# Expert tiles and the counting of picks as stages of one common list, with a first list of ten tiles

## The chip, the cores and the metric

One Trainium2 chip, and of it one core. The metric is the time of one execution on the device in microseconds (us), as the median over several runs. All numbers in the kernel are float32.

## The reference

Eight batches of 256 tokens with 256 features go through two layers. Layer 0 has an attention with a Gaussian bias, a cross attention and an attention whose output is scaled by a router; layer 1 has a retention, a block of two attentions with a feed-forward part, and last a mixture of eight experts. The last part is what the change is about, cut to its core:

```
x = x + _L0_attn_ref(_layernorm(x), ...)        # kernel: layer 1
x = x + _L0_xattn_ref(_layernorm(x), ctx, ...)  # layer 2
x = x + _L0_ffn_ref(_layernorm(x), ...)         # layer 3
x = x + _L1_attn_ref(_layernorm(x), ...)        # layer 4
x = x + _L1_xattn_ref(_layernorm(x), ctx, ...)  # layer 5
x = x + _L1_ffn_ref(_layernorm(x), ...)         # layer 6, the experts:

probs = softmax(einsum('bsd,ed->bse', x, router_w))
token_probs, probs_idx = top_k(probs, 2)                       # two of eight experts a token
y = gelu(einsum('bsd,fd->bsf', x, wgw) + wgb)                  # per expert, F = 1024
h = y * (einsum('bsd,fd->bsf', x, w1w) + w1b)
out = einsum('bsf,df->bsd', h, w2w) + w2b
acc = acc + out * g[..., None]                                 # g: the token's gate for this expert
```

## The kernel before

The kernel has two parts, one behind the other. `sequence_layers` runs layers 1 to 5 and the router for all eight batches. Its work is cut into stages (`score`, `key`, `weigh`, `close` and so on), and one hand-made table, `PLACES`, gives each stage of each batch a place in a list (`LIST`). Every engine goes through the same list and does its own share of each stage, in that order, and waits on semaphores for the others. Three batches are in flight at a time, in three slots (batch b uses slot b % 3, so batches 5, 6 and 7 use slots 2, 0 and 1). A PSUM tile of four banks, `quad`, holds the scores; four single banks go round for all other products. Towards the end of the list only batch 7's layer 5 is left: `score5`, `attend5`, `turn5`, `hidden5`, `close` 5, `norm5`, each of which needs the one before, and then `turn` 6 and `logits6`, the router. `logits6` and `choice6` find a batch's two experts a token and their gates (`pick`), which SyncE stores to device memory.

`experts` is the second part and begins when the first has ended on all engines. It loads all picks (L1800), and VectorE counts them: how many tokens each expert has up to each token, how many tiles of 128 tokens each expert needs, and where each pick falls. One-hot rows for each of the 32 groups of picks (L1986, L1987) and a product for each of them (L1823) make the list of the tokens of every tile. There are always 39 tiles (`TILES`), those of one expert in a row. GpSimd gathers each tile's weights by an indirect transfer (L2048) into one of three buffers (`BUFS`), and leaves the transfer out when the buffer holds that expert already; it gathers the tile's tokens (L2044) and scatters its results to `y_rows` (L2065). TensorE turns a tile's tokens (L1838), multiplies with the gate and up weights (L1853: 32 products, two instructions each) and, one tile later, with the down weights (L1864: 8 products). ScalarE applies the gelu (L1885), VectorE multiplies (L2009) and adds the bias (L2020). The eight PSUM banks go round over a tile's six uses. When VectorE has finished y of tile j-1, GpSimd issues the weights of tile j+2, then tokens, then the scatter of tile j-1. At the end SyncE and ScalarE load the rows of each token's two results, and VectorE adds them with the gates (L2030, L2035).

Of the kernel before, what the change touches and what calls it, by code (L numbers as in the profile page):

```python
# [33 lines left out]


PLACES = [
    ("clear", 0, 0, 4, 58, 314, 498, 642, 805, 963), ("open", 0, 1, 39, 61, 315, 499, 643, 806, 964),
    ("apply", 1, 2, 44, 74, 319, 505, 645, 810, 967), ("turn", 1, 5, 48, 80, 325, 509, 651, 813, 971),
# [5 lines left out]
    ("score", 1, 16, 86, 202, 360, 545, 681, 835, 1003), ("peak", 0, 17, 88, 203, 358, 544, 688, 841, 998),  # L44
    ("score", 2, 18, 93, 218, 368, 549, 710, 871, 1019), ("value1", 0, 19, 67, 140, 366, 555, 703, 869, 1013),
    ("key", 0, 20, 90, 210, 374, 557, 695, 864, 1010), ("peak", 1, 21, 94, 208, 376, 554, 699, 847, 1015),
    ("score", 3, 22, 97, 231, 385, 567, 720, 886, 1034), ("peak", 2, 23, 102, 227, 390, 556, 724, 885, 1043),
    ("weigh", 0, 24, 99, 229, 392, 561, 717, 876, 1041), ("key", 1, 25, 100, 228, 389, 560, 716, 879, 1022),
    ("keys2", 0, 26, 119, 268, 410, 565, 777, 918, 1056), ("key", 2, 27, 105, 238, 396, 562, 728, 893, 1046),
    ("peak", 3, 28, 106, 241, 395, 573, 726, 892, 1048), ("out", 0, 29, 111, 235, 404, 571, 729, 882, 1058),  # L50
    ("weigh", 1, 30, 108, 233, 400, 570, 721, 889, 1051), ("key", 3, 31, 110, 246, 402, 577, 740, 898, 1055),
    ("out", 1, 32, 113, 236, 408, 576, 735, 894, 1059), ("weigh", 2, 33, 112, 251, 407, 575, 730, 902, 1062),
    ("weigh", 3, 34, 116, 253, 413, 590, 747, 905, 1065), ("out", 2, 35, 118, 254, 416, 578, 742, 906, 1067),
    ("out", 3, 36, 120, 257, 420, 595, 751, 907, 1068), ("heads", 1, 37, 123, 263, 425, 598, 755, 911, 1072),
    ("close", 1, 38, 128, 266, 438, 602, 757, 919, 1078), ("apply", 2, 40, 130, 274, 443, 603, 761, 922, 1081),
# [64 lines left out]

ONCE = [("combine", 1, 3), ("combine", 5, 43)]


def listed():
# [7 lines left out]
def stages():  # L132
    return LIST

# [2062 lines left out]
```

## Time and profile before

| | |
|---|---|
| median of 3 runs | 1756.63 us (1746.05 to 1759.89) |
| profiled execution, its own time | 1750.37 us |
| span of the profiled execution | 1748.8 us |
| TensorE busy | 1546.1 us, 88% of the span |
| VectorE busy | 1000.3 us, 57% |
| ScalarE, GpSimd busy | 550.2 us (31%), 404.6 us (23%) |
| moved by all transfers | 120.40 MB |

The rows are read like this. PE is TensorE's products, PEld its weight loads, DVE VectorE, ACT ScalarE, POOL GpSimd, SP SyncE. Busy time counts the instructions that the trace records on an engine. A row of the order of time names the line, the operation, what is written and what is read, and how often; behind it, in brackets, stands how long the engine was idle before and what it waited for. PEclk is the granted TensorE clock as a share of full speed.

### The profile page before, as it was taken

The numbers are of one execution on the slowest core, as the hardware profiler recorded it, in microseconds if no ns is written. First come the engines' busy times: TensorE is split into PE (matmuls) and PEld (weight loads), VectorE is DVE, ScalarE is ACT, GpSimd is POOL, SyncE is SP. The second block draws the span as 40 slices with busy tenths as digits, with TensorE's granted clock in tenths as the row PEclk, the third lists the DMA queues.
The fourth block names the chain that finished last, engine by engine and source line by source line (L and its number), as shares of the span: only waits on it lengthen the run. The fifth ranks groups of instructions, "written<-read, shape, count | busy, mean of one in ns | idle before, by whom it ended". The sixth has DMA issues, their size and how long they took to land. (4 is left out here: it accounts for less than half of the span.)

```text
span 1748.8 us, 31528 instructions
## 1 busy us (share of the span) xinstructions
PE 1546.1 (88%) x12602; PEld 1210.2 (69%) x12602; DVE 1000.3 (57%) x2234; ACT 550.2 (31%) x1025; POOL 404.6 (23%) x421
## 2 busy tenths in 40 slices
PE   4889999899899999999999998875499999999994
PEld 4566666667676666776666765654498889888993
DVE  2355777687867777787777778766622222222224
ACT  2335344334234334434433432210022212212220
POOL 1111231222222123123122222331122222222220
PEclk9999999899999999999999999888599999999997
DMA  7000000000000000000000000000526554556514
GB/s 315 1 1 2 1 1 7 19 1 1 25 2 1 25 1 2 13 13 1 7 19 2 1 1 1 13 0 19 220 96 250 216 205 161 221 213 244 219 56 154
DMA packets 30864, 120.40 MB, mean 69 GB/s; under 512 B 7105, under 2 KB 23617, under 8 KB 26753
## 3 DMA queue, kind: packets, MB, share of 16 engines
q0 software_dynamic: 9360, 89.08, 13.1%
q1 hardware_dynamic: 17888, 16.69, 2.9%
q10 hardware_dynamic: 3472, 12.63, 1.8%
q8 instruction: 102, 1.67, 0.4%
q14 instruction: 42, 0.34, 0.1%
HBM read 156.21 MB, written 11.44 MB: 96 GB/s over the span
## 5 line engine op out<-in xcount | busy, mean ns | idle before, releaser
L1853 PE MATMUL e_bank<-e_x_T,e_weights 128*128 128x128 f32 x2496 | 291.1, 278 | 25.8 <-issue 24.9
L1853 PEld LDWEIGHTS e_bank<-e_x_T,e_weights 128*128 128x128 f32 x2496 | 287.8, 194 | 34.1 <-issue 31.6
L433 PE MATMUL bank<-weights,normed_T 128*128 128x256 f32 (+2 forms) x832 | 235.8, 425 | 15.4 <-ACT normed_T L1366 8.2
L928 DVE TENSOR_REDUCE row_max_slots<-quad 128x8 f32<-128x2048 f32 x96 | 219.8, 2289 | 49.4 <-PE quad L489 47.4
L2009 DVE SCALAR_TENSOR_TENSOR e_hidden<-e_bank,e_weights,e_gelu 128x128 f32<-128x128 f32 x312 | 87.9, 344 | 260.2 <-PE e_bank L1853 260.2
L1384 ACT ACTIVATE probs_T<-quad 128x2048 f32<-128x2048 f32 x96 | 180.2, 1877 | 137.9 <-PE quad L511 137.9
L433 PEld LDWEIGHTS bank<-weights,normed_T 128*128 128x128 f32 x832 | 154.6, 202 | 65.4 <-issue 33.1
L1885 ACT ACTIVATE e_gelu<-e_bank,e_weights 128x128 f32<-128x128 f32 x312 | 89.0, 368 | 311.3 <-PE e_bank L1853 311.3
L1569 POOL TENSOR_SCALAR ln_rstd<-ln_mean_var 128x2 f32<-128x2 f32 x72 | 18.1, 252 | 643.0 <-DVE ln_mean_var L873 642.9
L1864 PE MATMUL e_bank<-e_weights,e_hidden 128*128 128x256 f32 x624 | 141.0, 379 | 0.0
L489 PE MATMUL quad<-keys_T,queries_T 32*128 32x256 f32 x1536 | 115.0, 415 | 23.2 <-DVE row_max_slots L928 11.1
L1864 PEld LDWEIGHTS e_bank<-e_weights,e_hidden 128*128 128x128 f32 x624 | 115.6, 190 | 14.1
L511 PE MATMUL quad<-queries_T,keys_T 32*128 32x256 f32 x1536 | 111.4, 404 | 8.6 <-ACT probs_T L1384 5.9
L2048 POOL DMA_INDIRECT e_weights<-in_experts,e_weight_rows x39 | 40.8, 1047 | 325.5 <-DVE e_y L2020 304.5
L527 PE MATMUL bank<-probs_T,values 128*32 128x256 f32 x1536 | 106.8, 398 | 3.5 <-ACT probs_T L1384 3.5
L489 PEld LDWEIGHTS quad<-keys_T,queries_T 32*128 32x128 f32 x1536 | 72.2, 191 | 53.2 <-issue 17.2
L511 PEld LDWEIGHTS quad<-queries_T,keys_T 32*128 32x128 f32 x1536 | 71.1, 186 | 35.7 <-issue 32.2
L527 PEld LDWEIGHTS bank<-probs_T,values 128*32 128x32 f32 x1536 | 41.7, 112 | 45.6 <-issue 29.6
L1391 ACT ACTIVATE head_sums_T<-bank 128x256 f32<-128x256 f32 x96 | 36.7, 383 | 111.6 <-PE bank L527 108.1
L2020 DVE TENSOR_TENSOR e_y<-e_bank,e_weights 128x256 f32<-128x256 f32 x39 | 16.6, 425 | 96.4 <-PE e_bank L1864 96.4
L444 PE MATMUL bank<-constants,normed 128*128 128x128 f32 x320 | 53.0, 292 | 18.1 <-DVE normed L878 10.3
L1153 DVE TENSOR_TENSOR retained_T<-quad,constants 128x1536 f32<-128x1536 f32 x32 | 56.2, 1755 | 17.7 <-PE quad L718 16.9
(256 smaller groups left out, 2360.5 us busy)
## 6 DMA issues: line engine op xcount, KB each, us to landing
residual<-in_x SPq DMA_DIRECT2D x8, 256.0 KB, 2.9
context_T<-in_ctx_t SPq DMA_DIRECT2D x8, 256.0 KB, 2.7
weights<-in_w ACTq DMA_DIRECT2D x1, 2048.0 KB, 24.7
x_res<-residual SPq DMA_DIRECT2D x8, 256.0 KB, 2.1
x_norm<-normed SPq DMA_DIRECT2D x8, 256.0 KB, 3.0
e_acc<-x_res SPq DMA_DIRECT2D x1, 2048.0 KB, 10.3
e_y_of_token<-y_rows SPq DMA_DIRECT2D x8, 256.0 KB, 6.8
e_y_of_token<-y_rows ACTq DMA_DIRECT2D x8, 256.0 KB, 7.7
```

The source lines that it names most:

```text
L433: mm = nc.tensor.matmul(out, lhs(i, k), rhs(i, k), start=(k == 0), stop=(k == n - 1))
L444: tr = nc.tensor.transpose(bank[:, k * SEQ + j * P:k * SEQ + (j + 1) * P], src(j, k), ident)
L489: mm = nc.tensor.matmul(quad[:, h, j * SEQ:(j + 1) * SEQ], qs[s][a:a + SLOT, g, j * P:(j + 1) * P], kT[s][a:a + SLOT, g, :], start=True, s ...
L511: mm = nc.tensor.matmul(quad[:, h, k * SEQ:(k + 1) * SEQ], kT[s][a:a + SLOT, g, k * P:(k + 1) * P], qs[s][a:a + SLOT, g, :], start=True, s ...
L527: mm = nc.tensor.matmul(bank[h * SLOT:(h + 1) * SLOT, 0:SEQ], V[s][:, k, g * HP + h, 1:1 + SLOT], Pt[at % 2][:, h, k * SEQ:(k + 1) * SEQ], ...
L928: nc.vector.tensor_reduce(out, src, AX.X, ALU.max, negate=True).then_inc(max_ready, 1)
L1153: nc.vector.tensor_tensor(kept[:, :, :], quad[:, :, 0:QK], c("keep").unsqueeze(1).to_broadcast([P, HP, QK]), ALU.mult).then_inc(kept_ready, 1)
L1384: nc.scalar.activation(Pt[at % 2][:, :, :], quad[:, :, :], ACT.Exp).then_inc(exp_done, 1)
L1853: mm = nc.tensor.matmul(bank[:, i * TILE:(i + 1) * TILE], w(j % BUFS, name, F)[:, k, f * P:(f + 1) * P], xT[j % 2][:, k, :], start=(k == 0 ...
L1864: mm = nc.tensor.matmul(bank[:, t * DM:(t + 1) * DM], hid[n % 2][:, f, t * P:(t + 1) * P], w(n % BUFS, "wd", DM)[:, f, :], start=(f == 0), ...
L1885: nc.scalar.activation(gel[at % GELS][:, :], banks.get("wg", j, f // PAIR)[:, f % PAIR * TILE:(f % PAIR + 1) * TILE], ACT.Gelu, bias=w(j % ...
L2009: nc.vector.scalar_tensor_tensor(hid[j % 2][:, f, :], banks.get("wu", j, f // PAIR)[:, up:up + TILE], w(j % BUFS, "bu")[:, f:f + 1], gel[a ...
```

## The change

Both parts become one, `all_layers`, with one list. Stages of the experts are added to the list: `count` (three parts a batch), `plan` (two lists), `fetch` (the first loads), `tokens`, `up` (two halves a tile) and `down`.

- A batch's picks are counted in its own stages, while later batches' layers run: part 0 and part 1 on VectorE, with two products of 16 columns between them, and four products of one-hots behind part 1, added on VectorE in part 2. `picks` stay on chip.
- `plan` 1 makes a list of ten tiles (`FIRST_TILES`) from the full tiles of batches 0 to 5; `plan` 2 makes the other 29 tiles when all batches are counted. The number of tiles stays 39. The tiles of an expert no longer all stand in a row, since the second list comes back to the experts of the first.
- The tiles' data lie on what the layers no longer use: the weights of layers 1 to 3, slots 0 and 2, the probabilities; so the first weights are loaded when batch 7 has left layer 3, the second when batch 6 is through.
- The tiles use `quad` as four single banks that go round, where they had eight; `up` comes in two halves with `down` of the tile before between them or behind them.
- `PLACES` is a new table throughout, and so the order of the layers' stages differs in many places.

The core of the diff:

```
+FIRST_TILES = 10
+TILES_OF = {1: (0, FIRST_TILES), 2: (FIRST_TILES, TILES)}
 PLACES = [
...
+    ("count", 0, 320, 500, 656, 815, 980, 1287, 1321, 1346), ("count", 1, 329, 518, 663, 821, 984, 1294, 1326, 1350),
+    ("count", 2, 356, 558, 768, 917, 1073, 1303, 1333, 1356)]
+ONCE = [
+    ("combine", 0, 1, 2), ("combine", 0, 5, 15), ("plan", 1, 0, 1304), ("plan", 1, 1, 1307), ("fetch", 0, 0, 1310),
...
+        ew = [first_area[:, 0:EXPERTN], slot_areas[:, 0:EXPERTN], probs_area[:, 0:EXPERTN]]
+        tile_banks = Banks([quad[:, i, :] for i in range(HP)], [sem(f"quad{i}_full") for i in range(HP)],
+                           [sem(f"quad{i}_empty") for i in range(HP)], [0, 1, 2, 3])
...
         @block.tensor
+            def count(b, part):
...
+                if part == 1:
+                    bank = begin("n", b)
+                    pe.wait_ge(either_ready, b + 1)
...
+                    for i in range(2):
+                        mm = nc.tensor.matmul(bank[:, i * TT * E:(i + 1) * TT * E], c("keep")[:, i * P:(i + 1) * P], either, start=True, stop=True)
...
+                else:
+                    bank = begin("vt", b)
+                    for n in range(TT * TOPK):
+                        pe.wait_ge(hots_ready, b * TT * TOPK + n + 1)
+                        mm = nc.tensor.matmul(bank[:, 0:P], hots[:, (2 * n + 1) * P:(2 * n + 2) * P], hots[:, 2 * n * P:(2 * n + 1) * P],
+                                              start=(n == 0), stop=(n == TT * TOPK - 1))
...
+            def up(j, g):
+                if g == 0:
+                    pe.wait_ge(*tile_banks.drained("xT", j))
+                    pe.wait_ge(w_loaded[j % BUFS], 16 * (j // BUFS + 1))
+                for name in ("wg", "wu"):
+                    bank = tile_begin(name, j, g)
...
+            def down(j, _):
+                bank = tile_begin("y", j)
+                pe.wait_ge(gel_used, FT * (j + 1))
...
-            turn_tokens(0)
-            for j in range(TILES + 1):
...
         @block.vector
+            def count(b, part):
...
+                past = hots[:, 0:TT * TOPK * (P - 1)].rearrange("p (n v) -> p n v", n=TT * TOPK)
+                shape = [P, TT * TOPK, P - 1]
+                step(nc.vector.tensor_tensor(past, spot.unsqueeze(2).to_broadcast(shape), number[:, 0:P - 1].unsqueeze(1).to_broadcast(shape),
+                                             ALU.is_ge))
+                settle()
+                step(nc.vector.tensor_reduce(tile, past, AX.X, ALU.add))
...
+                for n in range(TT * TOPK):
+                    step(nc.vector.tensor_scalar(hots[:, 2 * n * P:(2 * n + 1) * P], number, spot[:, n:n + 1], None, ALU.is_equal))
+                    nc.vector.tensor_scalar(hots[:, (2 * n + 1) * P:(2 * n + 2) * P], number, tile[:, n:n + 1], code[:, n:n + 1],
+                                            ALU.is_equal, ALU.mult).then_inc(hots_ready, 1)
...
-            for n in range(TOPK * TT_ALL):
-                if n >= 4:
-                    dve.wait_ge(hot_used, n - 3)
...
         @block.gpsimd
+            def fetch(n, _):
...
+                if n == 0:
...
+                    pool.wait_ge(places_listed, 1)
+                    for j in range(XBUFS):
+                        load_tokens(j)
+                elif n == 1:
+                    pool.wait_ge(*banks.filled("o", last, 3))
+                    pool.wait_ge(*banks.drained("k", last, 3, 1))
+                    load_weights(0)
+                elif n == 2:
+                    for s in (0, 2):
+                        pool.wait_ge(x_stored[s], 16 * slot_uses(s))
+                        pool.wait_ge(xn_stored[s], 16 * slot_uses(s))
+                    pool.wait_ge(gate_done, last)
+                    pool.wait_ge(*banks.filled("lg", last - 1, 6))
+                    load_weights(1)
+                else:
+                    for name in ("k", "qs"):
+                        pool.wait_ge(*banks.filled(name, last, 4, 1))
+                    load_weights(2)
...
+            def down(j, _):
+                pool.wait_ge(y_ready, j + 1)
+                if j + BUFS < TILES:
+                    if j + BUFS == FIRST_TILES:
+                        pool.wait_ge(weights_listed, 2)
+                    load_weights(j + BUFS)
...
-                if j >= 1:
-                    pool.wait_ge(y_ready, j)
-                at = AHEAD + j
-                if at < TILES:
-                    load_weights(at % BUFS, w_index[:, at:at + 1])
...
```

The order on TensorE where the layers end and the tiles begin, before. L444 turns tokens, L433 is a product of the layers (128x8: the router; the last two of 128x256: batch 7's hidden and second feed-forward product), L1818 and L1823 make the list, L1838, L1853 and L1864 are a tile's tokens, up and down products.

```order
L444 MATMUL bank<-constants,normed 128x128 x8
L433 MATMUL bank<-weights,normed_T 128x8 x4
L433 MATMUL bank<-keys_T,weights 128x256 x4
L433 MATMUL bank<-weights,keys_T 128x256 x4
L444 MATMUL bank<-constants,normed 128x128 x4
L433 MATMUL bank<-weights,normed_T 128x8 x4
L235 UNCONDITIONAL_BRANCH
L1813 UNCONDITIONAL_BRANCH
L1818 MATMUL e_bank<-e_either_choice,e_constants 128x128
L1818 MATMUL e_bank<-e_either_choice,e_ones 128x128
L1823 MATMUL e_bank<-e_one_hot_half,e_one_hot_row 128x41 x32
L1838 MATMUL e_bank<-e_constants,e_x 128x128 x2
```

The same place on TensorE in the changed kernel. L556 and L545 are the layers' turning and products (slot_1 is batch 7), L962 and L968 the counting's products, L995 a tile's tokens, L1007 its up products, into `quad`.

```order
L927 MATMUL bank3<-slot_1 128x257 x2
L545 MATMUL bank0<-weights5,slots_0_and_2 128x8 x4
L556 MATMUL bank1<-constants,slot_1 128x128 x4
L995 MATMUL quad<-constants,slots_0_and_2 128x128 x4
L545 MATMUL bank2<-slot_1,weights5 128x256 x4
L962 MATMUL bank3<-counting_notes,constants 128x16 x2
L545 MATMUL bank0<-weights5,slot_1 128x256 x4
L1007 MATMUL quad<-slots_0_and_2,weights_1_to_3 128x128 x32
L968 MATMUL bank1<-one_hots_of_batch 128x128 x4
L995 MATMUL quad<-constants,slots_0_and_2 128x128 x2
L1007 MATMUL quad<-slots_0_and_2 128x128 x16
L1015 MATMUL quad<-weights_1_to_3,heads_T_and_row_max_slots 128x256 x8
```

The tokens of tiles 0 and 1 stand ahead of batch 7's hidden product, and tile 0's up products right behind batch 7's second feed-forward product; batch 7's last turning and router come behind tile 1.

On VectorE, in the layer 5 of batches 6 and 7, before: hidden values of batch 6 (L1280, L1287), then batch 7's values and its scores (L1195 to L1232).

```order
L1280 TENSOR_SCALAR queries_T0<-bank2,weights5 128x256 x2
L1287 SCALAR_TENSOR_TENSOR keys_T0<-queries_T0 128x512
L1195 COPY values1<-bank1 128x2x256
L1226 TENSOR_TENSOR queries_T1<-bank2,constants 128x384
L1228 TENSOR_REDUCE row_max1<-queries_T1 128x1
L1229 TENSOR_REDUCE row_max1<-queries_T1 128x1
```

The same place in the changed kernel. L1460 and L1467 are batch 6's hidden values, L1528 and the lines behind it the counting of batch 5.

```order
L1460 TENSOR_SCALAR slots_0_and_2<-bank0,weights5 128x256 x2
L1467 SCALAR_TENSOR_TENSOR slots_0_and_2<-slots_0_and_2 128x512
L1528 TENSOR_TENSOR counts_before<-bank1,counts_before 128x8
L1530 TENSOR_TENSOR counting_notes<-bank1,counts_before 128x16
L1532 TENSOR_TENSOR counts_before<-bank1,counts_before 128x8
L1534 TENSOR_TENSOR counting_notes<-counting_notes 128x2x8 x2
L1538 TENSOR_REDUCE counting_notes<-counting_notes 128x4
L1540 TENSOR_SCALAR counting_notes<-counting_notes 128x4
L1542 TENSOR_SCALAR counting_notes<-counting_notes 128x4
L1546 TENSOR_TENSOR one_hots_of_batch<-counting_notes,plan 128x508
L1549 TENSOR_REDUCE counting_notes<-one_hots_of_batch 128x4
```

Batch 5's counting, with eight one-hots behind the last row shown, now stands between batch 6's hidden values and batch 7's values and scores.

## Rows read from the trace of the kernel before

**Rows 1.** The page: span, TensorE's busy time, granted clock in 40 slices.
```profile
span 1748.8 us, 31528 instructions
PE 1546.1 (88%) x12602; PEld 1210.2 (69%) x12602; DVE 1000.3 (57%) x2234; ACT 550.2 (31%) x1025; POOL 404.6 (23%) x421
PEclk9999999899999999999999999888599999999997
```
**Rows 2.** Windows: stretch, length, busy time by engine, clock, transfer share, GB/s.
```profile
core 0: us, PE busy (x) PEld busy (x) DVE busy (x) ACT busy (x) POOL busy (x), PEclk, DMA share, GB/s
100.00:1140.00 1040.00, 973.49 (x8532) 689.76 (x8530) 765.20 (x1510) 401.17 (x598) 257.52 (x260) 0.96 0.02 7
1140.00:1232.00 92.00, 57.65 (x297) 45.54 (x289) 55.38 (x155) 12.87 (x23) 17.96 (x22) 0.80 0.04 12
1232.00:1267.30 35.30, 15.76 (x70) 14.95 (x70) 24.82 (x107) 0.40 (x2) 6.14 (x6) 0.50 0.70 262
1267.30:1720.30 453.00, 427.64 (x3181) 405.94 (x3182) 103.64 (x349) 104.79 (x351) 109.67 (x110) 0.99 0.47 182
1720.30:1748.80 28.50, 3.45 (x16) 2.68 (x15) 14.94 (x34) 0.00 (x0) 1.94 (x2) 0.63 0.68 230
1164.40:1213.90 49.50, 36.09 (x154) 28.96 (x154) 28.88 (x95) 6.79 (x13) 7.92 (x15) 0.86 0.04 12
1312.00:1320.00 8.00, 8.00 (x60) 7.50 (x58) 2.25 (x8) 1.94 (x7) 1.96 (x2) 1.00 0.99 391
```
**Rows 3.** TensorE in order of time at the seam: start, length, line.
```profile
1213.88 1.99 PE L433 MATMUL bank<-weights,keys_T 128*128 128x256 f32 x8 [1.78 <-DVE keys_T L1287]
1224.04 1.09 PE L444 MATMUL bank<-constants,normed 128*128 128x128 f32 x4 [8.16 <-DVE normed L878]
1225.90 1.85 PE L433 MATMUL bank<-weights,normed_T 128*128 128x8 f32 x8 [0.78 <-ACT normed_T L1366]
...
1248.33 13.87 PE L1823 MATMUL e_bank<-e_one_hot_half,e_one_hot_row 128*128 128x41 f32 x64 [11.43 <-DVE e_one_hot_half L1987]
...
1267.32 2.91 PE L1853 MATMUL e_bank<-e_x_T,e_weights 128*128 128x128 f32 x12 [0.47 <-ACT e_x_T L1874]
```
**Rows 4.** Chain of waits in the experts: start, length, what.
```profile
1411.05 3.46 PE e_bank L1864 x16
...
1425.33 3.88 issue
1429.20 9.01 PE e_bank L1853 x64
...
1653.58 7.14 PE e_bank L1853 x64
1660.95 3.46 PE e_bank L1864 x16
1664.40 1.78 issue
1666.18 7.38 PE e_bank L1853 x64
```
**Rows 5.** TensorE's waits from 1240 us to the end: in all, times, longest.
```profile
PE e_bank L1853 <- issue: 24.9, 18, 3.9
```
**Rows 6.** The tile weights: issues (ns min/median/max), and landings.
```profile
L2048 POOL DMA_INDIRECT e_weights<-in_experts,e_weight_rows x39: 1005/1022/1757, 1243.5 to 1700.1; - x39
...
DMA to landing us min/median/max: 2.1/11.0/18.4
```
**Rows 7.** The page: GpSimd's transfer queue.
```profile
q0 software_dynamic: 9360, 89.08, 13.1%
```
**Rows 8.** VectorE in order of time: prices by size.
```profile
1153.39 0.69 DVE L1237 TENSOR_TENSOR queries_T<-bank,row_max 128x512 f32<-128x512 f32 x1
...
1239.70 0.16 DVE L1941 TENSOR_TENSOR e_tile_ends<-e_tile_ends 128x7 f32<-128x7 f32 x1
...
1247.77 0.29 DVE L1986 TENSOR_SCALAR e_one_hot_row<-e_constants,e_places_row 128x128 f32<-128x128 f32 x1
...
1260.73 0.30 DVE L1987 TENSOR_SCALAR e_one_hot_half<-e_constants,e_places_half 128x41 f32<-128x41 f32 x1
```
**Rows 9.** The page's groups: VectorE on a tile's up products.
```profile
L2009 DVE SCALAR_TENSOR_TENSOR e_hidden<-e_bank,e_weights,e_gelu 128x128 f32<-128x128 f32 x312 | 87.9, 344 | 260.2 <-PE e_bank L1853 260.2
```

More of the change, by code:

```diff
@@ L140 @@
-KEY_USES = [(b, int(name[4]) if name != "place4" else 4) for name, b, n in stages() if name in ("keys1", "keys2", "keys3") or (name, n) == ("place4", 0)]
-def layer_of(i):
-    return i // PT4 + 1, i % PT4
 LN_EPS, HEAD_EPS, X_EPS = 1e-5, 1e-5, 1e-3
@@ L188 @@
 EXPERT, EXPERTN = packing([("wg", KT * F), ("wu", KT * F), ("wd", FT * DM), ("bg", FT), ("bu", FT), ("b2", DM)])
-PLAN, PLANN = packing([("ident", P), ("before", P), ("number", P), ("edge", LISTED * HALVES), ("code", TOPK * TT_ALL),
-                       ("count", TOK // TILE), ("row", 1), ("spare", LISTED * HALVES)])
+PLAN, PLANN = packing([("number", P), ("code", TT_ALL * TOPK), ("row", 1), ("spare", 1), ("first", E)])
+NOTES, NOTESN = packing([("chosen", TT * TOPK * E), ("either", TT * E), ("before", TT * E), ("places", 12)])
@@ L416, in xb_number @@
             return 5 * (b // SLOTS) + m
+        plan_ = sb("plan", [P, PLANN])
+        code_T = sb("codes_by_expert_and_tile", [P, P])
+        note_ = sb("counting_notes", [P, NOTESN])
+        hots = sb("one_hots_of_batch", [P, 2 * TT * TOPK * P])
+        counted = sb("counts_before", [P, TT, E])
+        quota = sb("tiles_in_first_list", [P, E + 1])
+        expert = sb("tile_experts", [P, TILES])
+        w_index, x_index, y_index = [sb(f"{name}_rows", [P, TILES], U32) for name in ("weight", "token", "result")]
@@ new lines, in list_, with tile_begin @@
+            def list_(i, part):
+                if part == 0:
+                    return
+                n = TILES_OF[i][1] - TILES_OF[i][0]
+                bank = begin("list", i)
+                pe.wait_ge(chosen_ready, i)
+                pe.wait_ge(codes_ready, BATCH - 2 if i == 1 else BATCH)
+                nc.tensor.matmul(bank[:, 0:n], code_T[:, :], notes[i][:, SELECT[0]:SELECT[0] + n], start=True, stop=True)\
+                    .then_inc(*banks.fills("list", i))
+            def tile_begin(*key):
+                bank = tile_banks.take(*key)
+                if tile_banks.reused(*key):
+                    pe.wait_ge(*tile_banks.free(*key))
+                elif tile_banks.turn == 1:
+                    pe.wait_ge(exp_done, len(ORDER))
+                    pe.wait_ge(kept_ready, BATCH * PT4)
+                return bank
@@ new lines, in down @@
+            def down(j, _):
+                bank = tile_begin("y", j)
+                pe.wait_ge(gel_used, FT * (j + 1))
+                for f in range(FT):
+                    mm = nc.tensor.matmul(bank[:, 0:DM], hid[j % 2][f // PAIR][:, f % PAIR, :], ew_(j, "wd", DM)[:, f, :],
+                                          start=(f == 0), stop=(f == FT - 1))
+                mm.then_inc(*tile_banks.fills("y", j))
+            mine = dict(count=count, plan=list_, tokens=turn_tokens, up=up, down=down,
+                        score=score, peak=peak, key=key, weigh=weigh, out=out_, heads=heads, turn=turn, close=close, combine=combine, query1=query(1),
@@ L1322, in _ @@
+            mine = dict(count=count, plan=plan_list, up=up, down=down,
+                        score=score, peak=peak, out=out_, open=open_, apply=apply, close=close, key1=key1, mean1=mean1, coefs1=coefs1,
                         combine=combine, value1=value1, value2=value2, query3=query3, factor3=factor3, value3=value3, scale3=scale3,
```

836 lines of the change are left out of this document (425 added, 411 removed), and 84 rows, old and new, of the table PLACES.

## The prediction

> **What bounds the kernel now.** I read the page first, then the windows by stage, the order of TensorE's work at the seam, and the chain of waits through the experts. The page [rows 1] shows TensorE busy for 88% of the span, with a dent in the granted clock at about 70% of it. The windows [rows 2] say where the other 12% lies. In the layers (100 to 1140 us) TensorE is busy 973.5 of 1040 us, so 66.5 us are idle. From 1140 to 1232 us, where only the last batches run, it is busy 57.7 of 92; from 1232 to 1267.3 us, where the picks are counted, 15.8 of 35.3 at a granted clock of 0.50 of full, the lower of the two levels (1.2 GHz); in the experts (1267.3 to 1720.3 us) 427.6 of 453; and 28.5 us at the end are mostly transfers and the sum on VectorE.
>
> The seam is the hole. TensorE's last large product of the layers (batch 7's second feed-forward product, the later 8 instructions of the row at 1213.88) ends at 1215.9 us, the first expert product begins at 1267.3 [rows 3]: 51.4 us, in which it does only small work for the layers, 1.09 us of transposes and 1.85 us of router logits, and the one-hot products of the list (13.87 us that wait for VectorE).
>
> In the experts a tile without a wait takes 10.82 us: from 1653.58 to 1664.40 in the chain, 7.14 us of up products, 0.23 us of transposes, 3.46 us of down products [rows 4]. 39 such tiles are 422.0 us, the stretch has 453.0. The 31.0 us more are pauses like the 1.78 and 3.88 us there, and up products that run slower (9.01 us) behind a long pause. The trace has no releaser for the pauses (24.9 us "issue" in all [rows 5]); they stand before up products, each about 12.6 us after the down product that frees the buffer (1653.58 to 1666.18), in one case 14.7 us (1414.51 to 1429.20), so they are the wait for weights. A load lands 11.0 us after its issue in the median [rows 6].
>
> **The change part by part.** The sum is made against the profiled execution, 1750.4 us (span 1748.8); the median of the runs shown is 1756.6, 6.2 above it, within their spread (1746.1 to 1759.9), so I add nothing for that.
>
> *The hole, -51.4 us.* Tile 0's up product now stands on TensorE right behind batch 7's second feed-forward product. The list of those tiles needs batches 0 to 5 only.
>
> *What is put on VectorE ahead of it, +6.* A batch's counting is some 13 instructions on 8 to 16 numbers at about 0.2 us from start to start (0.16 us each [rows 8]), two on 508 numbers at 0.69, four pairs of one-hots at 0.42 a pair (32 pairs between 1247.77 and 1261.03; the first and the last row are shown) and one addition at 0.3: 2.6 + 1.4 + 1.7 + 0.3 = 6.0 us. Ahead of batch 7's hidden product now stand batch 5's counting (6.0), the first list (about 30 small instructions, 6.2) and the start of batch 6's (0.6): 12.8 us. From 1164.4 to 1213.9 us VectorE is idle 20.6 of 49.5 us [rows 2], so the bounds are 0 and 12.8. I take 6: half of the idle time lies where batch 7's own chain waits for TensorE, and work put there delays nothing; the first list lies where the chain needs VectorE itself.
>
> *The weights of tiles 0 to 2, 0.* The four token loads and the first weights are issued when the first list is done, about 13 us before tile 0's turn; at 1.02 us an issue [rows 6] and 11.0 us to land the first weights come about as late as tile 0 can start. The next two go out when batch 6's gates are done, one tile before they are wanted. A late landing here costs a few us; it is in the term for stalls. One rule speaks against issuing here. The issues of the trace take 1.02 us in the median and 1.76 at most [rows 6]; the longest one ran beside VectorE's counting. The Trainium skill (SBUF — State Buffer, section "SBUF: two separate sides") says that GpSimd cannot write the descriptors of its own transfers while certain VectorE instructions hold the port that both share, so that such transfers seem blocked. By the rows' median the seven issues cost nothing on the path; by the rule, with the longest issue for each, they would cost 7 x 0.74 = 5 us and the sum would be 1700.
>
> *The layers, +9.* The counting of batches 0 to 4 is 30 us more on VectorE, and on TensorE six products a batch, 12 instructions of 0.11 (64 in 7.14 us [rows 4]) to 0.23 us (8 in 1.85 [rows 3]): 1.3 to 2.8, say 1.8, so 9 us. TensorE is the engine without room here, so I charge its 9. VectorE has 275 idle us of 1040 [rows 2]; each count stands in two or three pieces, and behind the long piece TensorE has several products that need nothing of VectorE. The bounds are 0 (all in the 66.5 idle us) and 9 + 30 = 39. The table also moves other stages; I put that at 0, and 15 either way into the range.
>
> *The tiles, -31.0 + 6.* Loads become more. The 89.08 MB of GpSimd's queue [rows 7] are 24 loads of 3.285 MB (6416 numbers on 128 partitions) and 78 transfers of 0.131 MB; counting the reference's picks for its inputs, the old list (five, four or six tiles an expert in a row, three buffers) gives 24 too. The first list holds 3, 3, 2 and 2 tiles of experts 0 to 3 and the second returns to them, so tiles 0 to 21 load each and the sum is 31. But a load also gets more time: it is issued when tile j's y is done and wanted by tile j+3, and between lie now three half up products (half of 7.14 each) and a down product, 3 x 3.57 + 3.46 = 14.2 us, where it was one tile, 10.8. That covers the usual 12.6 us, and the 14.7 all but 0.5. The transfers keep up: during a load the queue moves 391 GB/s over 8 us with its ramp [rows 2], so 3.55 MB a tile take about 9 of 10.8 us. So the 31.0 go, and I put 6 back for first tiles, VectorE's 6 us bursts of counting batches 6 and 7, and the second list. Bounds: 0 and 40 (31 loads at today's 31.0/24 = 1.3 us).
>
> *Work that is left behind the start, +5.6.* Batch 7's transposes and logits (2.9 us [rows 3]), and the products that count batches 6 and 7 (2.7).
>
> *End, 0*: same transfers, same sums.
>
> Sum: 1750.4 - 51.4 + 6 + 9 - 31.0 + 6 + 5.6 = 1694.6, so **1695 us**.
>
> **The rivals.**
> *Counting on the path (0.13).* If every burst of five counts holds TensorE, because the score buffer waits for VectorE's maximum, the layers cost 39 instead of 9: 1725 us. For it: VectorE is 74% busy there. Against: the places between products that don't need it.
> *Weights wait as before (0.10).* 31 loads at 1.3 us: 40 instead of 6, 1729 us. For it: 22 loads in a row, where now two of five tiles skip theirs. Against: 3.4 us more time for each.
> *Four PSUM banks instead of eight (0.05).* TensorE would wait for a drained bank. VectorE's four instructions on a bank are 1.4 us (344 ns each [rows 9]) and at least one other half product of 3.57 us lies between a bank's filling and its next turn. Were that eaten and 1 us lost a tile, 1734 us.
> *Slower than before (0.05): loads that land late.* The longest landing is 18.4 us [rows 6]. Were that usual with 22 loads in a row, tokens and y rows in the same queue, each load would be 7.4 us later, 1.6 of which (14.2 - 12.6) are covered: 31 x 5.8 = 180 us, so 1869 us. It decides from 2.0 us of waiting a load ((1750 - 1689)/31), a landing at 14.6 us. Against: the rate above.
> *The change doesn't do what it says (0.05).* Tile 0 is held behind a wait in GpSimd's or TensorE's queue until batch 7 is through, and the layers and tiles give back the rest: 1745 us.
>
> **How the numbers follow.** The forecast has 0.62, with a range of its own of 1678 to 1712. Adding the counting on the path (1725) and the waiting weights (1729) gives 0.85 of the cases; the bounds of the layers' term below (9 less, and the table's 15 less) reach 1671. So 1672 to 1732. A measurement of this kernel tells about 1% from no change, 17.6 us. Faster by more than that, below 1739: the first four cases, 0.90, less 0.05 for two of them coming together: 0.85. Slower, above 1774: 0.05 and 0.01 for others, 0.06. The rest is 0.09.
>
> **What would show it.** Right: the first expert product near 1231 us (1215.9 + 6 + 9) instead of 1267.3, with no idle stretch over 5 us behind it; granted clock at 1.0 from there on; 39 tiles in about 430 us, with 112 MB in GpSimd's queue (31 loads). Wrong: TensorE's waits for weights above 15 us in sum; the last score of the layers more than 20 us later; a token transpose that waits for its transfer ahead of batch 7's hidden product.

## The result, and the profile after

The changed kernel takes **1660.6 us** (median of 4 runs, 1656.6 to 1669.7) where the kernel before, timed beside it, takes 1751.3. The ratio is 0.949 with a 95% interval from 0.944 to 0.954, so it is 81 to 99 us faster. The forecast was 1695, with a range from 1672 to 1732: the direction is right, the gain is 91 us where 55 was forecast, and the time lies below the range.

The page of the changed kernel, the lines that answer to [rows 1] and [rows 7]:

```profile
span 1661.1 us, 31741 instructions
PE 1521.1 (92%) x12634; PEld 1195.6 (72%) x12634; DVE 1025.3 (62%) x2370; ACT 551.9 (33%) x1027; POOL 405.5 (24%) x421
PEclk9999999999999999999999999999899999999997
q0 software_dynamic: 9360, 112.07, 17.3%
```

The dent in the granted clock has shrunk from four slices (8885) to one (8), TensorE is busy for 92% of the span instead of 88%, and GpSimd's queue moves the 112 MB of 31 loads. The windows by stage (stretch, length, busy time by engine, clock, transfer share, GB/s; compare [rows 2]):

```profile
core 0: us, PE busy (x) PEld busy (x) DVE busy (x) ACT busy (x) POOL busy (x), PEclk, DMA share, GB/s
100.00:1120.00 1020.00, 959.63 (x8510) 682.99 (x8509) 779.72 (x1611) 398.88 (x592) 257.22 (x257) 0.98 0.02 7
1120.00:1209.38 89.38, 67.70 (x399) 52.15 (x398) 70.72 (x209) 14.60 (x27) 25.17 (x28) 0.89 0.18 64
1209.38:1632.00 422.62, 422.15 (x3214) 405.67 (x3213) 125.14 (x441) 106.67 (x353) 109.90 (x112) 1.00 0.67 260
1632.00:1661.10 29.10, 3.56 (x17) 2.79 (x15) 14.95 (x34) 0.00 (x0) 1.94 (x2) 0.62 0.67 226
```

From the first expert product on, TensorE is idle for 0.5 of 422.6 us, at the full clock. The same engine in order of time at the seam, in answer to [rows 3] (start, length, line):

```profile
1207.55 1.99 PE L545 MATMUL bank<-weights,slot 128*128 128x256 f32 x8 [1.42 <-DVE slot L1467]
1209.38 7.31 PE L1007 MATMUL quad<-slots_and,weights_to 128*128 128x128 f32 x64
1216.52 1.06 PE L968 MATMUL bank<-one_hots_of_batch 128*128 128x128 f32 x8
...
1235.48 0.60 PE L556 MATMUL bank<-constants,slot 128*128 128x128 f32 x4
...
1239.49 0.96 PE L545 MATMUL bank<-weights,slot 128*128 128x8 f32 x8
```

Line 545 at 1207.55 is batch 7's second feed-forward product, line 1007 the first expert product; it follows without a gap. The products that count batch 6 (line 968) and batch 7's transposes and logits (lines 556 and 545) now lie behind it, between the tiles.

Three stretches add up to the forecast and to the profiled execution's own time, 1662.9 us (the last product of the kernel before ends 3.45 us behind 1720.3, the last window of [rows 2]; of the changed one 3.56 us behind 1632.0):

| stretch | before | forecast | measured |
|---|---|---|---|
| to the first expert product | 1267.3 | 1215.9 + 6 + 9 = 1230.9 | 1209.4 |
| from it to the end of the last product | 456.4 | 456.4 - 31.0 + 6 + 5.6 = 437.0 | 426.2 |
| from there to the end, and around the span | 26.7 | 26.7 | 27.3 |
| sum | 1750.4 | 1694.6 | 1662.9 |

So 21.5 us of the miss lie ahead of the first expert product and 10.8 in the tiles.

### The profile page after: what moved, and what is told of

The parts are those of the page before. It is cut to its first block, busy times and chain, and to the rows that moved or that the text cites. A ratio compares the mean times of both kernels' runs of the same rounds, so it can differ in the third digit from the quotient of the medians.

```text
span 1661.1 us, 31741 instructions
## 1 busy us (share of the span) xinstructions
PE 1521.1 (92%) x12634; PEld 1195.6 (72%) x12634; DVE 1025.3 (62%) x2370; ACT 551.9 (33%) x1027; POOL 405.5 (24%) x421
## 4 chain that ended last, share of the span: by engine, by line
PE 58%; DVE 8%; issue 2%; ACT 1%; POOL 1%; DMA 1%; DVEq 0%; ACTq 0%; POOLq 0%
PE quad L1007 17%; PE bank L545 14%; PE quad L1015 8%; PE quad L623 3%; PE quad L601 3%; PE bank L639 2%; PE bank L556 2%; DVE eads_T_and_row_max_slots L1108 2%; PE quad L830 1%; PE bank L845 1%; PE bank L927 1%; PE bank L611 1%; PE bank L715 1%; DVE weights L1681 1%; PE bank L648 1%
## 5 line engine op out<-in xcount | busy, mean ns | idle before, releaser
L1108 DVE TENSOR_REDUCE eads_T_and_row_max_slots<-quad 128x8 f32<-128x2048 f32 x96 | 219.8, 2290 | 42.3 <-PE quad L601 38.3
L1752 ACT ACTIVATE nd_slots_and_head_sums_T<-quad 128x2048 f32<-128x2048 f32 x96 | 180.3, 1878 | 124.4 <-PE quad L623 124.0
L545 PE MATMUL bank<-weights,slots_and 128*128 128x256 f32 (+2 forms) x400 | 109.7, 415 | 4.7 <-ACT slots_and L1734 3.8
L1007 PE MATMUL quad<-slots_and,weights_to 128*128 128x128 f32 x832 | 97.2, 275 | 0.5 <-ACT slots_and L1905 0.5
L1007 PE MATMUL quad<-slots_and 128*128 128x128 f32 x832 | 97.1, 275 | 0.0
L1007 PE MATMUL quad<-slots_and,nd_slots_and_head_sums_T 128*128 128x128 f32 x832 | 97.0, 275 | 0.0
L1007 PEld LDWEIGHTS quad<-slots_and,weights_to 128*128 128x128 f32 x832 | 95.5, 192 | 1.1 <-ACT slots_and L1905 0.7
L1007 PEld LDWEIGHTS quad<-slots_and 128*128 128x128 f32 x832 | 95.7, 192 | 0.5
L1007 PEld LDWEIGHTS quad<-slots_and,nd_slots_and_head_sums_T 128*128 128x128 f32 x832 | 95.5, 192 | 0.4
L545 PE MATMUL bank<-weights_to,slots_and 128*128 128x256 f32 x360 | 90.3, 395 | 3.5 <-ACT slots_and L1734 2.8
L545 PEld LDWEIGHTS bank<-weights,slots_and 128*128 128x128 f32 x400 | 70.0, 190 | 29.7 <-issue 19.8
L601 PE MATMUL quad<-slots_and 32*128 32x256 f32 x960 | 70.1, 406 | 10.4 <-DVE eads_T_and_row_max_slots L1108 6.0
L623 PE MATMUL quad<-slots_and 32*128 32x256 f32 x960 | 69.9, 405 | 10.5 <-DVE eads_T_and_row_max_slots L1108 6.6
L545 PEld LDWEIGHTS bank<-weights_to,slots_and 128*128 128x128 f32 x360 | 67.2, 196 | 17.0 <-issue 5.2
L545 PE MATMUL bank<-weights,slot 128*128 128x256 f32 (+2 forms) x240 | 67.3, 421 | 4.6 <-ACT slot L1734 2.2
```

Source lines behind the costliest of these rows:

```text
L545: mm = nc.tensor.matmul(out, lhs(i, k), rhs(i, k), start=(k == 0), stop=(k == n - 1))
L601: mm = nc.tensor.matmul(quad[:, h, j * SEQ:(j + 1) * SEQ], qs[s][a:a + SLOT, g, j * P:(j + 1) * P], kT[s][a:a + SLOT, g, :], start=True, s ...
L623: mm = nc.tensor.matmul(quad[:, h, k * SEQ:(k + 1) * SEQ], kT[s][a:a + SLOT, g, k * P:(k + 1) * P], qs[s][a:a + SLOT, g, :], start=True, s ...
L1007: mm = nc.tensor.matmul(bank[:, i * TILE:(i + 1) * TILE], ew_(j, name, F)[:, k, f * P:(f + 1) * P], xT[j % 2][:, k, :], start=(k == 0), st ...
L1108: nc.vector.tensor_reduce(out, src, AX.X, ALU.max, negate=True).then_inc(max_ready, 1)
L1752: nc.scalar.activation(Pt[at % 2][:, :, :], quad[:, :, :], ACT.Exp).then_inc(exp_done, 1)
```

## The experiments

The layers of two traces can be laid side by side at one mark: the start of their last softmax score, the last product of line 511 before and of line 623 after. In TensorE's order of time (start, length, line), in the kernel before and in the changed one:

```profile
1095.04 1.60 PE L511 MATMUL quad<-queries_T,keys_T 32*128 32x256 f32 x16
```
```profile
1087.49 1.15 PE L623 MATMUL quad<-slot 32*128 32x256 f32 x16 [0.71 <-ACT nd_slots_and_head_sums_T L1752]
```

The mark is 7.5 us earlier after the change, though 60 products on TensorE and 115 instructions on VectorE more stand ahead of it. All runs by this mark (in the modified kernels the lines have other numbers; the products are the same ones):

| run | order of the layers' stages | counting of batches 0 to 4 | last softmax score | first expert product | from it to the end of the last product | time: ratio to before (95% interval) |
|---|---|---|---|---|---|---|
| before | old | behind the layers | 1095.0 | 1267.3 | 456.4 | 1 |
| e1 | old | behind the layers | 1094.8 | 1267.7 | 454.3 | one run |
| e2 | new | behind the layers | 1085.0 | 1260.1 | 460.7 | 0.992 (0.989 to 0.996) |
| e3 | old | among them, after as many stages | 1115.3 | 1243.6 | 425.9 | 0.974 (0.969 to 0.979) |
| e9 | old | among them, behind the same stages as after | 1121.6 | 1252.4 | 426.0 | 0.971 (0.968 to 0.975) |
| e8 | new | among them, behind the same stages as e3 | 1101.0 | 1222.6 | 425.4 | 0.955 (0.952 to 0.959) |
| e4 | new | in one piece behind them | 1085.0 | 1253.6 | 427.1 | 0.969 (0.965 to 0.974) |
| after | new | among them | 1087.5 | 1209.4 | 426.2 | 0.949 (0.944 to 0.954) |
| e5 | as after, tiles behind all layers | as after | 1087.4 | 1225.8 | 425.8 | 0.957 (0.952 to 0.961) |
| e6 | as after, loads issued later | as after | 1080.8 | 1201.9 | 450.2 | 0.964 (0.959 to 0.968) |
| e7 | as after, 39 loads | as after | 1082.5 | 1204.1 | 426.1 | 0.948 (0.945 to 0.952) |
| e10 | as after | as after | 1082.9 | 1204.2 | 425.7 | one run |

**The kernel before again (e1).** No edit.

> The kernel before, unchanged, for a second trace. In the first one the last softmax score of the layers (line 511) starts at 1095.0 us, in the changed kernel (line 623) at 1087.5, though the changed kernel has 60 more TensorE products and 115 more VectorE instructions ahead of it. If that difference belongs to the order of the stages, the last score starts again at 1095 +- 2 us and the mean granted clock from 100 to 1100 us is again 0.96 to 0.97. If the clock's dips fall differently from run to run and that is all the difference, the last score moves by 5 us or more.

The mark came at 1094.75 us and the time was 1749.0 us: the layers before repeat themselves. The 7.5 us belong to the change; by all five traces of the changed kernel's own layers in the table they are 7 to 14.

**The new order alone (e2).** The kernel before, with its list of stages written out in the changed kernel's order; the first rows of it:

```diff
-LIST = listed()
+LIST = [
+    ("clear", 0, 0), ("open", 0, 0), ("combine", 0, 1), ("apply", 0, 1), ("turn", 0, 1), ("mean1", 0, 0), ("tanh1", 0, 0),
...
```

> The kernel before with its layers' stages in the order in which the changed kernel has them; nothing else is changed, the counting stays behind the layers. If the new order is what made the layers short (theory 1), the last softmax score starts near 1079 to 1088 us instead of 1095, with a higher granted clock from 100 to 1100 us, and the kernel is 8 to 16 us faster (ratio 0.991 to 0.995). If the order is worth nothing and the traces differ by chance (theory 2), the last score stays at 1095 +- 3 and the ratio at 1.000 +- 0.002.

The order alone brings 10 us by the mark and 8 to 19 us of the time. In its trace, batch 7's second feed-forward product (4.59 + 3.78) ends at 1208.4 us instead of 1215.9:

```profile
1085.04 1.15 PE L702 MATMUL quad<-queries_T,keys_T 32*128 32x256 f32 x16 [0.71 <-ACT probs_T L1575]
1204.59 3.78 PE L624 MATMUL bank<-weights,keys_T 128*128 128x256 f32 x8 [1.77 <-DVE keys_T L1478]
```

Theory 1 stands for the order, and e4 below, with the same order and no counting ahead of the mark, has it at 1085.0 too. Up to the mark the same 8780 products take 994.8 us instead of 1001.4, and TensorE is idle for 3.4 us less: two thirds of the 10 us are time of the products themselves, at a mean granted clock of 0.97 instead of 0.96. Which of the many moved stages bring that was not taken apart. The traced execution (1747.6 us) is the longest of twelve whose median is 1735.8: behind the mark, its stretch to the first expert product and its tiles are 2.8 and 4.3 us longer than before.

**The counting in the old order (e3).** The changed kernel, its layers' stages in the old order, the counting stages at the same number of stages from the start.

> The changed kernel with the layers' stages in the order of the kernel before; the counting, the lists and the tiles stand at the same number of layers' stages as in the changed kernel. If the order is what the layers gained by and the counting costs TensorE what I charged (theory 1: table -15, counting +9), the last softmax score starts at 1095 + 6 to 9 = 1101 to 1104 us and the time is 1673 to 1678 us. If the order is worth nothing (theory 2), the score stays at 1087 to 1090 and the time at 1661. If the order is worth 8 us and the counting nothing, 1095 and 1669.

Worse than any theory: the mark is 20.3 us later than in the kernel before, and the whole is 1700 us, near the forecast by chance: the layers lose more than it charged and the tiles gain more. Laid against the kernel before product by product (the order is the same), e3 leads by 1.6 us just ahead of the third count's product at 621.3 us and lags by 7.6 some 20 us later; around the fourth the lag grows from 8.5 to 13.5, around the fifth from 11.2 to 17.9. At the third and the fourth, TensorE's long wait is not for the counting's own product. VectorE's long piece of the counting stands ahead of what the layers need: at the third ahead of a small instruction whose result ScalarE waits for (line 1370), at the fourth ahead of a row maximum (line 1325). In the kernel before, TensorE waits 0.98 us and not at all at these two products:

```profile
628.30 0.84 ACT L2029 ACTIVATE eads_T_and_row_max_slots<-bank,gauss_tanh_bias 128x256 f32<-128x256 f32 x2 [7.22 <-DVE gauss_tanh_bias L1370]
629.68 3.78 PE L762 MATMUL bank<-weights,slots_and 128*128 128x256 f32 x8 [4.42 <-ACT slots_and L1951]
768.77 2.05 PE L818 MATMUL quad<-slots_and 32*128 32x256 f32 x16 [3.28 <-DVE eads_T_and_row_max_slots L1325]
```

TensorE at the fifth count:

```profile
902.08 1.06 PE L762 MATMUL bank<-weights_to,eads_T_and_row_max_slots 128*128 128x17 f32 x8
904.52 0.59 PE L1179 MATMUL bank<-counting_notes,constants 128*128 128x16 f32 x4 [1.37 <-DVE counting_notes L1732]
...
905.60 1.94 PE L856 MATMUL bank<-nd_slots_and_head_sums_T,slots_and 128*32 128x256 f32 x16
...
911.28 3.78 PE L762 MATMUL bank<-weights_to,eads_T_and_row_max_slots 128*128 128x256 f32 x8
```

The small counting product (line 1179 here, 962 in the changed kernel) stands in TensorE's queue and waits 1.37 us for VectorE's notes; behind it the products run at the lower clock (0.50 of full from 905.6 to 914.8 us): 1.94 and 3.78 us for what takes 1.07 and 1.99 otherwise.

**The counting behind the layers (e4).** The list of stages with the fifteen counting stages of batches 0 to 4 moved ahead of batch 5's.

> The changed kernel with the counting of batches 0 to 4, which stands among the layers, moved behind them in one piece ahead of batch 5's counting. The prediction charged 9 us for it among the layers (TensorE's products, VectorE's work hidden). By that charge the last softmax score starts 7 to 9 us earlier, at 1079 to 1081 us. If the counting is hidden whole, it starts at 1087.5 +- 2. If VectorE's 30 us of it held TensorE as well, near 1060. Behind the layers the five counts stand ahead of batch 7's chain on VectorE, 5 x 6 = 30 us of which the idle time there (some 20 us) hides a part: the first expert product 10 to 30 us later behind the last score than in the changed kernel, so the whole is 5 to 30 us slower.

The mark is at 1085.0 us. In five traces of the changed kernel's own layers (the first one, e5, e6, e7 and e10 below) it lies at 1087.5, 1087.4, 1080.8, 1082.5 and 1082.9, on both sides of that: among the layers, in this order, the counting costs nothing that can be seen beside the 7 us by which the traces differ. In one piece it costs 36 us by the ratios: in the trace, which is of the longest of six runs, the first expert product is 44.2 us later, and the seam looks like the old one, TensorE waiting for VectorE's one-hots at the lower clock:

```profile
1160.09 1.00 PE L1179 MATMUL bank<-counting_notes,constants 128*128 128x16 f32 x4 [6.42 <-issue]
1164.93 2.06 PE L1185 MATMUL bank<-one_hots_of_batch 128*128 128x128 f32 x8 [3.84 <-DVE one_hots_of_batch L1773]
1168.09 1.01 PE L1179 MATMUL bank<-counting_notes,constants 128*128 128x16 f32 x4 [1.09 <-DVE counting_notes L1732]
```

I had expected 5 to 30 us more; the small products' waits on TensorE were not in that sum.

**The counts' places, in the new order and in the old (e8, e9).** In the new order each counting stage was set behind the stage that it followed in e3, a few places off; for batch 4:

```diff
 ("open", 7, 0),
-("count", 4, 0),
 ("score", 6, 6), ("apply", 7, 1),
+("count", 4, 0),
 ("logits3", 5, 0), ("count", 4, 1), ("gates3", 5, 0),
```

> The changed kernel (new order of the layers' stages) with each counting stage of batches 0 to 4 set right behind the stage that it followed in the run with the old order, which lost 20 us by the last softmax score. If it was the counts' places that cost there (theory: places), this kernel loses 10 to 20 us: last softmax score near 1097 to 1107, time 1671 to 1681 us. If it is the order of the stages around them that has room for them (theory: order), the score stays at 1081 to 1089 and the time at 1656 to 1666.

> The changed kernel with the old order of the layers' stages, and each counting stage of batches 0 to 4 set right behind the stage that it follows in the changed kernel. Theory places: the 20 us shrink to 5 or less, last softmax score at 1095 to 1100, time 1680 to 1685. Theory order: they stay, score at 1110 to 1117, time 1695 to 1703.

In the new order the mark goes to 1101.0, 16.0 us behind e4, and the time to 1673.8 us. Both lie in the range of the theory of places. The loss falls at three batches: a lead of 4.1 us over e4 becomes a lag of 1.1 at batch 1's count, the lag grows from 0.6 to 7.0 at batch 2's, which here has both its first stages in a row, and from 8.1 to 16.2 at batch 4's. At batch 1's, TensorE waits 2.43 us for a bank that VectorE empties behind the long piece; at the other two it waits for the notes, 2.88 and 3.59 us. TensorE at batch 4's count, and in the changed kernel at the same products:

```profile
892.97 1.06 PE L761 MATMUL bank<-weights_to,eads_T_and_row_max_slots 128*128 128x17 f32 x8
897.63 1.00 PE L1178 MATMUL bank<-counting_notes,constants 128*128 128x16 f32 x4 [3.59 <-DVE counting_notes L1731]
898.56 1.94 PE L855 MATMUL bank<-nd_slots_and_head_sums_T,slots_and 128*32 128x256 f32 x16
...
905.23 3.76 PE L761 MATMUL bank<-slot,weights_to 128*128 128x256 f32 x8
```
```profile
883.35 1.07 PE L545 MATMUL bank<-weights_to,eads_T_and_row_max_slots 128*128 128x17 f32 x8
884.26 0.60 PE L962 MATMUL bank<-counting_notes,constants 128*128 128x16 f32 x4
884.79 1.07 PE L639 MATMUL bank<-nd_slots_and_head_sums_T,slots_and 128*32 128x256 f32 x16
```

VectorE at the same time in e8 (with an instruction of GpSimd), and in the changed kernel:

```profile
893.11 2.29 DVE L1324 TENSOR_REDUCE eads_T_and_row_max_slots<-quad 128x8 f32<-128x2048 f32 x1 [0.17 <-PE quad L817]
896.19 1.26 POOL L2202 TENSOR_TENSOR slot<-slot,row_vectors 128x512 f32<-128x512 f32 x1 [2.14 <-DVE slot L1274]
896.25 1.23 DVE L1731 TENSOR_TENSOR counting_notes<-counting_notes 128x16 f32<-128x16 f32 x1
```
```profile
883.58 0.17 DVE L1515 TENSOR_TENSOR counting_notes<-counting_notes 128x16 f32<-128x16 f32 x1
883.67 2.29 DVE L1108 TENSOR_REDUCE eads_T_and_row_max_slots<-quad 128x8 f32<-128x2048 f32 x1
```

In the changed kernel VectorE writes the notes ahead of a row maximum of 2.29 us, and the product of line 962 waits for nothing; in e8 it writes them behind that maximum, the product waits 3.59 us, and the products behind it run at the lower clock (0.50 of full from 898.5 to 907.5 us). The last addition of the notes also takes 1.23 us there instead of 0.17, and ends with GpSimd's instruction; so it does in e3 at 903.14 us, where that is most of the wait of 1.37.

In the old order (e9) the new neighbours did not help: the mark is at 1121.6, and TensorE's longest wait at a count is again for a row maximum behind the counting, 4.76 us at 774.6. The theory of places fits e8 and falls with e9, the theory of order falls with e8: neither alone explains the 20 us. A place is good or bad by what VectorE and TensorE have to do around it, and where it is bad, a count loses 5 to 9 us.

**The tiles behind the layers (e5).** In the list, all stages of tiles, batch 7's counting and the second list behind batch 7's last stage.

> The changed kernel with every stage of a tile, and batch 7's counting and the second list, moved behind the last stage of the layers; the first list, the token loads and the first weights stay where they are. In the changed kernel the first expert product starts at 1209.4 us, right behind batch 7's second feed-forward product; here it has to wait for batch 7's last normalisation, transposes and router logits, which in the kernel before ended 11.9 us behind that product (1215.87 to 1227.75). If the tiles among batch 7's last layers hide just that wait, the first expert product is 11 to 13 us later, and the time 1671 to 1675 us. If the clock falls in that gap and the first tiles run at the lower level as before (8.65 instead of 7.31 us for a tile's up products), 2 to 4 us more. If the list of six batches is all that matters and the place of the tiles nothing, 1661.

```profile
1207.48 1.99 PE L761 MATMUL bank<-weights,slot 128*128 128x256 f32 x8 [1.42 <-DVE slot L1683]
1220.39 1.09 PE L772 MATMUL bank<-constants,slot 128*128 128x128 f32 x4 [7.19 <-DVE slot L1274]
1222.25 1.85 PE L761 MATMUL bank<-weights,slot 128*128 128x8 f32 x8 [0.78 <-ACT slot L1950]
...
1225.83 9.02 PE L1223 MATMUL quad<-slots_and,weights_to 128*128 128x128 f32 x64 [0.78 <-ACT slots_and L2121]
```

The first expert product is 16.4 us later, where 11 to 13 were expected: batch 7's logits end 14.6 us behind its second product instead of 11.9, and the first tile's tokens are turned behind them, 1.7 us more. Its up products run at the lower clock, 9.02 us instead of 7.31. The median is 13.9 us longer (1674.5), as expected. Of the hole of 51.4 us, this part, from 1209.5 to 1225.8, is what running among batch 7's last layers hides; the other 35 went by the early list and the early loads.

**The loads issued later (e6).** In GpSimd's stage of a tile:

```diff
                 pool.wait_ge(y_ready, j + 1)
-                if j + BUFS < TILES:
...
-                    load_weights(j + BUFS)
                 at = j + 1 + XBUFS
...
+                if j + BUFS < TILES:
...
+                    pool.wait_ge(*tile_banks.filled("wu", j + 1, 1))
+                    load_weights(j + BUFS)
```

> The changed kernel with the load of tile j+3's weights issued one half of a tile later: GpSimd waits for the later half of tile j+1's up products, after it has issued tile j's stores and tokens. The time from the issue to the first product that needs the weights falls from 14.2 to about 10.8 us, what it was before. If that lead is what took away the waits for weights (theory 1, the prediction's step), about 31 loads wait 1.3 to 1.9 us each: 40 to 59 us, so 1700 to 1720 us, and TensorE's waits ahead of the up products are in the trace again. If the waits of the kernel before had another cause (a slower transfer, or the order of up and down products), they stay away and the time is 1661 +- 4.

The waits come back, and with them 24.1 us of the tiles' stretch (450.2 instead of 426.2). TensorE's waits in that run from 1200 to 1660 us (in all, times, longest), and one of them in its timeline:

```profile
PE quad L1007 <- issue: 18.6, 18, 1.8
```
```profile
1433.23 3.81 PE L1007 MATMUL quad<-slots_and,nd_slots_and_head_sums_T 128*128 128x128 f32 x32 [0.92 <-issue]
```

Before the change they were 18 too [rows 5]. So the lead is what took them away. The price is 24 us where 40 to 59 were expected, with 18 waits for 31 loads; I read it so that a wait for one tile's weights also gives the next load more time.

**A load for every tile (e7).** The factor that makes GpSimd skip a load set to zero:

```diff
-step(nc.vector.scalar_tensor_tensor(again, again, float(2 * E * P), expert[:, since:hi], ALU.mult, ALU.add))
+step(nc.vector.scalar_tensor_tensor(again, again, 0.0, expert[:, since:hi], ALU.mult, ALU.add))
```

> The changed kernel without the rule that a tile whose expert is already in its buffer loads nothing: 39 loads of 3.285 MB instead of 31. If the load has room in its 14.2 us and the queue keeps up (3.55 MB in 10.8 us are 329 GB/s), the time stays at 1661 +- 4 us. If the number of loads costs something (a rival's 1.3 us a load), 8 more are 10 us: 1671. If the queue's rate is at its limit, each load is late by more than the one before and the time rises by 20 us or more.

GpSimd's queue on its page, and TensorE's only wait from the first expert product on:

```profile
q0 software_dynamic: 9360, 138.35, 21.3%
```
```profile
PE quad L1007 <- issue: 0.3, 1, 0.3
```

26 MB more, and nothing changes: 426.1 us for the tiles, TensorE waits 0.3 us, 1658.4 us. With this lead the number of loads has no price.

**The changed kernel again (e10).** No edit.

> The changed kernel, unchanged, for a second trace. The two runs whose layers are the changed kernel's own (weights loaded later, weights loaded for each tile) had the last softmax score at 1080.8 and 1082.5 us, with 34 and 38 us at the lower clock before it, where the first trace had 1087.5 and 51. If the clock's dips fall by chance from run to run, this trace has the score anywhere from 1080 to 1088 and the first expert product 121 to 122 us behind it; the tiles take 425.8 +- 1 us from their first to their last product whatever the layers did.

The mark came at 1082.85, the first expert product 121.3 us behind it at 1204.17, and the tiles took 425.7 us; the time was 1656.7 us. The tiles repeat themselves to 1 us, the layers vary by 7.

No run points to a version that beats the changed kernel.

## Why the prediction was right and where it failed

- **The hole, -51.4: right.** The first expert product stands directly behind batch 7's product, and nothing behind it waits more than 0.5 us. e5 shows that the place among the last layers is needed for 16.4 of it.
- **VectorE's work ahead of batch 7's hidden product, +6: too much.** From the mark to the end of batch 7's second product it takes 123.3 us without that work (e2) and 122.1 and 121.5 with it (the two traces after). In e2 that product ran at the lower clock, 3.78 us instead of 1.99; without these 1.8 us it is 121.5. So the work costs under 1 us there, near its lower bound, 0, and some 5 of the 6 did not come.
- **The weights of tiles 0 to 2, 0: right.** Nothing waits for them. The rule of the Trainium skill (SBUF — State Buffer, section "SBUF: two separate sides"), that GpSimd can be kept from writing descriptors while VectorE holds the port that both share, priced the seven issues 5 us dearer. They took 1.22, 0.96, 0.95, 0.95, 1.07, 1.13 and 1.00 us, 0.1 more in sum than seven of the median 1.02: no hold of that kind shows in this trace. The hold that the runs do show is the other way round, of VectorE by GpSimd (last section).
- **The layers, +9: this step failed, and it is the largest part of the miss.** It set the new table at 0, without a row for that, and the counting at TensorE's own 9 us. By the mark the layers are 7.5 us shorter and not 9 longer, which is 16.5 of the 21.5 us. The table is worth 10 us by the mark (e2 and e4 against two traces before); the counting, in this order, nothing that can be seen (e4 against five traces). The rival "counting on the path" (1725) was no phantom either: its mechanism, TensorE waiting for a row maximum that stands behind VectorE's counting, is in e3 and e9, and in the old order the same counting costs 20 to 27 us, in the new order a few places off 16 (e8). What I had no row for is that the new order has room for it.
- **The tiles, -31.0 + 6: the mechanism was right, the size was not.** The longer lead takes the waits away (e6 gives them back). The sum had it at 14.2 us; from a load's issue to the tile's first up product the trace has 13.2 in the median, where a tile that waited for nothing had 9.4 before. But nothing used the 6 us put back for stalls: TensorE is idle for 0.5 us. And the surplus of the tiles was taken from a window that ends at 1720.3 us, ahead of the last tile's last 3.45 us: it was 34.5, not 31.0. The rivals of the four banks (1734), of the late loads (1869) and of the held tile (1745) fall with the same 0.5 us of idle time and the start at 1209.4. That 31 loads may cost more than 24 (rival "weights wait as before", 1729) falls with e7.
- **Work left behind the start, +5.6: 4.5.** Batch 7's transposes and logits took 0.60 + 0.96, since they run at the full clock, and the counting and list products of batches 6 and 7 2 x 1.06 + 0.52 + 0.30.
- **The end, 0: right**, 25.5 us behind the last product's end against 25.1.

The range's low end, 1671, allowed for 24 us in the layers' term (9 less and 15 less), and 16.5 came there. It left out the lower bounds that the prediction itself had named for VectorE's work (0 instead of 6) and for the stalls of the tiles (0 instead of 6), and the runs lie near both; the slip of 3.45 us was in no bound. Together they carry the time below the range.

## What to carry to other kernels

When a change brings a new order for stages that it does not touch, price the order as a part of its own: here it brought 10 us, and it decided whether some 39 us of added work (30 on VectorE, 9 on TensorE) cost nothing or 20. Where added work costs something on a full TensorE, look for two things: a long piece of it that stands, on another engine, ahead of a result that TensorE waits for (4.42 and 3.28 us in e3), and a small product that waits for that engine's small result (3.59 us in e8). Each costs its wait and the slow products behind it; the changed kernel avoids the second by writing the notes ahead of the long maximum. And take a stage's surplus from its first to its last product, not from a window that ends elsewhere.

## What the runs showed of the hardware that was not expected

A short wait can cost more than its length. In e8 TensorE waited 3.59 us, and the stretch around it became 8.1 us longer than in e4, since products behind the wait took 1.94 and 3.76 us instead of 1.07 and 1.99; in e3 a wait of 1.37 us was followed by the same lower clock.

A short instruction of VectorE can be held by one of GpSimd. In the traces before, after, of e3 and of e8, 21 of VectorE's TENSOR_TENSOR instructions on at most 64 numbers a partition take over 0.7 us, most others of that size under 0.2. All 21 began after a TENSOR_TENSOR of GpSimd and ended within 0.05 us of its end, like the 1.23 us beside 1.26 in e8 above. Others that began beside one were not held (0.17 us at 335.1 us in the trace after, reading a PSUM bank).

One and the same program's layers end up to 7 us apart from run to run, mostly by the dips of the granted clock. From 100 to 1080 us, in the changed kernel and in e6, whose layers are the same:

```profile
100.00:1080.00 980.00, 925.44 (x8268) 658.32 (x8267) 749.57 (x1534) 383.39 (x572) 240.35 (x238) 0.98 0.02 7
```
```profile
100.00:1080.00 980.00, 923.24 (x8338) 657.12 (x8338) 754.82 (x1544) 389.01 (x576) 241.55 (x240) 0.99 0.02 7
```

In the same time e6 gets through 70 products more, at a mean clock of 0.99 instead of 0.98, and its last softmax score comes 6.7 us earlier. A difference of a few us in such a stretch needs more than one trace of each kernel.
